# Five rounds instead of six in the first attention's loop, and unread TensorE products in three pauses of the prologues

### What does this kernel compute?

```python
def attention_0(x):                      # x (8, 512, 128), after a layer norm
    q, k, v = split(x @ Wqkv + bqkv)     # each (8, 512, 16, 8)
    scores = einsum('bthd,bshd->bhts', q, k / sqrt(8)) + triu(-10000, 1)
    context = einsum('bhts,bshd->bthd', softmax(scores), v)
    return context.reshape(8, 512, 128) @ Wout + bout

def ffn_0(x):                            # counts of a top-2 gate weigh 8 experts
    _, idx = top_k(x @ gate_w.T + gate_b, 2)
    counts = zeros(8).at[idx.reshape(-1)].add(1.0)
    return einsum('bseh,e->bsh', relu(einsum('bsd,ehd->bseh', x, expert_w) + expert_b), counts) / idx.size

xn = layernorm(x);  x = x + attention_0(xn) + ffn_0(xn)
xn = layernorm(x);  x = x + attention_1(xn) + ffn_1(xn)   # ffn_1: a shared expert and a routed top 2 of 8
```

### What does the change do?

The first attention has five items a group instead of six, all of 1024 elements per partition. Items 0 and 1 are as before; items 2 and 3 take one more block each; the fifth holds the blocks left of both pairs of heads, one half of the item for each pair (`last_maxima`, `last_scores`). The weighing, the context's transposition and the generic work move to other rounds. From the third sequence on the first attention projects queries, keys and values with three products of float16 halves. The transfer of the blank indices is issued in eight parts. TensorE runs products that nobody reads (`keep_busy`): 28 in the prologue of the first attention, 24 and 9 in that of the second. The core of the diff:

```diff
-NI = (6, 8)
+NI = (5, 8)
+QUADS = (3, 4)
-SCORED = (2, 4)
+BUSY = (28, 24, 9)
-GENERIC = ({4: "A"}, {5: "A", 7: "B"})
-CONTEXTS = (3, 3)
-NORM = (3, 4)
+GENERIC = ({2: "A"}, {5: "A", 7: "B"})
+CONTEXTS = (4, 3)
+NORM = (4, 4)
-WEIGH_AT = (1, 0)
+WEIGH_AT = ({0: 1, 1: 2, 3: 0}, {0: 2, 2: 3, 4: 0, 6: 1})
...
+def made(l, n):
+    G, p = divmod(n, NI[l])
+    return 16 * G + 2 * (p + 1) if l == 1 else 12 * G + (2, 4, 6, 8, 12)[p]
+
+def scored(l, n):
+    return 4 * (n + 1) if l == 1 else made(0, n)
...
+        w_halves = (lp[:, 0, 1, :, :].rearrange("p k q -> p (k q)")[:, 0:6 * D].rearrange("p (t s n) -> p t s n", t=3, s=2), w_proj)
...
                 else:
-                    tiles = [t[:, :, 0:P]]
+                    tiles = [t.rearrange("p i (j q) -> p (i j) q", j=2)[:, :, 0:P]]
...
-                    if l == 0 and (G, p) == (8, 0):
+                    if l == 0 and p == 3 and 8 <= G < 16:
                         act.wait_ge(cleared, 5)
+                        few = slice((G - 8) * SLOT_TILES // 8, (G - 7) * SLOT_TILES // 8)
                         with nc.allow_non_contiguous_dma(reason="one index per slot"):
-                            act.dma_start(rows.ap().rearrange("(k p) w -> p k w", p=P)[:, :, ROW - 1:ROW].bitcast(I32),
-                                          spare.unsqueeze(2)).then_inc(d_blank, 16)
+                            act.dma_start(rows.ap().rearrange("(k p) w -> p k w", p=P)[:, few, ROW - 1:ROW].bitcast(I32),
+                                          spare[:, few].unsqueeze(2)).then_inc(d_blank, 16)
...
-                        if l == 0 and p // 2 == 2:
-                            src, dst = src[:, :, 0:2 * P], dst[:, :, 0:2 * P]
...
                         elif p // 2 == 1:
-                            src, dst = pair[:, :, 0:3 * P], dst[:, :, 12:15]
+                            dst = dst[:, :, 11:15]
                         else:
-                            src, dst = pair[:, :, 0:3 * P], dst[:, :, 7:12:2]
+                            dst = mx4[:, G % 2, :, 7:9].rearrange("p (j i) c -> p i j c", i=2)
+                            src = src.rearrange("p h (j q) -> p h j q", j=2)
...
-                    if l == 0 or b < 2:
+                    if b < 2:
                         return False
-                    pe.wait_ge(w_lo_ok, 1)
-                    pe.wait_ge(x_lo_ok, b - 1)
+                    pe.wait_ge(w_lo_ok, l + 1)
+                    if l == 0:
+                        pe.wait_ge(x0_ok, 2 * (b - 1))
+                    else:
+                        pe.wait_ge(x_lo_ok, b - 1)
                     return True
...
                     elif p // 2 == 1:
                         for h in range(2):
-                            block(h, slice(0, 3 * P), slice(3 * P, S), slice(0, 3 * P), **whole).then_inc(a["m_ps"], 1)
-                    else:
+                            block(h, slice(0, P), slice(2 * P, 3 * P), slice(P, 2 * P), **whole)
                         for h in range(2):
-                            block(h, slice(0, P), slice(P, 2 * P), slice(0, P), **whole)
-                        for h in range(2):
-                            block(h, slice(P, 3 * P), slice(2 * P, 3 * P), slice(0, 2 * P), **whole).then_inc(a["m_ps"], 1)
+                            block(h, slice(P, S), slice(3 * P, S), slice(0, 3 * P), **whole).then_inc(a["m_ps"], 1)
...
+                def last_maxima(n, hp):
+                    i, pair = slot_of(n // NI[0]), pair_of("M", 0, n)
+                    if hp == 0:
+                        take_ring("M", n)
+                    else:
+                        pe.wait_ge(a["m_ps"], made(0, n) - 2)
+                    for qb in (1, 2):
+                        at = slice(2 * P * hp + (qb - 1) * P, 2 * P * hp + qb * P)
+                        for h in range(2):
+                            rows = slice(64 * hp + 32 * h, 64 * hp + 32 * h + 32)
+                            last = mm(pair[:, h, at], qst[rows, i, qb * P:(qb + 1) * P], kst[rows, i, 0:P], start=True, stop=True)
+                            if qb == 2:
+                                last.then_inc(a["m_ps"], 1)
+
+                def last_scores(n, hp):
+                    i, pair = slot_of(n // NI[0]), pair_of("S", 0, n)
+                    if hp == 1:
+                        take_ring("S", n)
+                    else:
+                        pe.wait_ge(a["s_ps"], scored(0, n) - 2)
+                    for h in range(2):
+                        rows = slice(64 * hp + 32 * h, 64 * hp + 32 * h + 32)
+                        mm(pair[:, h, 2 * P * hp:2 * P * (hp + 1)], kst[rows, i, 2 * P:3 * P], qst[rows, i, 2 * P:S],
+                           start=True, stop=True).then_inc(a["s_ps"], 1)
+
+                def keep_busy(bank, n):
+                    full = mask_q[:, :, :].rearrange("p k q -> p (k q)") if l == 0 else xsplit[:, 0, (B - 1) * S:B * S]
+                    for _ in range(n):
+                        mm(bank, ident16[:, :], full, start=True, stop=True)
+
                 values(0)
+                keep_busy(banks[0], BUSY[l])
...
                 def turn_ahead(p):
+                    if l == 1 and p == 1:
+                        keep_busy(banks[2], BUSY[2])
...
+                        if l == 0 and p == NI[0] - 1:
+                            if more:
+                                last_maxima(n_max, 0)
+                            if G >= 0:
+                                last_scores(n, 1)
+                            if more:
+                                last_maxima(n_max, 1)
+                            if G >= 0:
+                                last_scores(n, 0)
```

More of the change, by code:

```diff
@@ L62, in generic @@
         table = {(1, "A"): ("v", 1), (2, "A"): ("q", 2), (3, "A"): ("k", 2)}
-        last = {(1, "A"): ("counts", 0), (2, "A"): ("weights0", 0), (3, "A"): ("weights1", 0)}
+        last = {(0, "A"): ("counts", 0), (1, "A"): ("weights0", 0), (2, "A"): ("weights1", 0)}
     else:
@@ L402, in fold_logs @@
                     if b >= 2:
-                        sp.wait_ge(a["s_ps"], SCORED[l] * NI[l] * NG * (b - 1))
+                        sp.wait_ge(a["s_ps"], scored(l, NI[l] * NG * (b - 1) - 1))
                     for half in range(2):
@@ L440, in _ @@
                         sp.wait_ge(a["spilled"], 48 * (b + 2))
-                        sp.wait_ge(a["s_ps"], SCORED[l] * NI[l] * NG * b)
+                        sp.wait_ge(a["s_ps"], scored(l, NI[l] * NG * b - 1))
                         for i in range(NG):
@@ L523, in _ @@
             for n in range(NI[0] * GT):
-                kind = n % NI[0] // 2
+                G, p = divmod(n, NI[0])
+                kind = p // 2
                 t = probs_of(n)
@@ L528, in _ @@
                     tiles = [t[:, h, :].rearrange("p (k q) -> p k q", k=KB)[:, 0:KB:KB - 1, :] for h in range(2)]
+                elif kind == 0:
+                    tiles = [t[:, :, 0:P]]
                 else:
-                    tiles = [t[:, :, 0:P]]
+                    tiles = [t.rearrange("p i (j q) -> p (i j) q", j=2)[:, :, 0:P]]
                 for t in tiles:
                     last = gp.affine_select(out=t, in_=t, compare_op=ALU.is_ge, fill=0.0, base=0,
-                                            pattern=[[0, 2], [1, P]], channel_multiplier=-1)
+                                            pattern=[[0, t.shape[1]], [1, P]], channel_multiplier=-1)
                 last.then_inc(a["sel_ok"], 1)
-                b, step = divmod(n // (NI[0] // 2) - 2 * NG, 5)
-                if 0 <= b < B and n % (NI[0] // 2) == 0 and step < 2:
+                turn, step = divmod(2 * G + p // 3, 5)
+                b = (turn + 2) % B
+                if turn < B and p in (0, 3) and step < 2:
                     cols = slice(b * S, (b + 1) * S)
@@ L541, in _ @@
                     else:
-                        pool.wait_ge(x0_ok, 2 * b + 1)
+                        pool.wait_ge(x0_ok, 2 * turn + 1)
                         gp.tensor_tensor(xsplit[:, 1, cols], xnT[:, cols], xsplit[:, 0, cols], ALU.subtract).then_inc(x0_ok, 1)
@@ L563, in rows_out @@
                 if b == 0:
-                    pool.wait_ge(d_blank, 16 * (1 + SLOT_TILES // 3))
+                    pool.wait_ge(d_blank, 16 * (8 + SLOT_TILES // 3))
                 elif b >= 2:
@@ L853, in attention_scalar @@
                         tiles_out(l, b)
+                    act.wait_ge(wready, 1)
+                    nc.scalar.activation(w_halves[0][:, :, 0, :], wproj[:, 0, :, :], ACT.Copy).then_inc(w_hi_ok, 1)
                     maxima_out(0)
@@ L896, in attention_scalar @@
                         n = NI[l] * G + p
-                        act.wait_ge(a["s_ps"], SCORED[l] * (n + 1))
+                        act.wait_ge(a["s_ps"], scored(l, n))
                         if n >= PSLOTS:
@@ L1160, in maxima @@
                     if l == 0:
-                        dst = mx4[:, G % 2, heads, :]
+                        dst, src = mx4[:, G % 2, heads, :], pair[:, :, :]
```

(51 more changed lines are left out.)

16 lines of the change are left out of this document (7 added, 9 removed).

### Where does the old version spend its time?

One profiled execution on the slowest core, in us unless ns is written; L12 is line 12 of the kernel. 1 busy time (PEld: TensorE's weight loads), 2 busy tenths in 40 slices (PEclk: granted clock), 3 DMA queues, 4 the chain that ended last, 5 costly groups with the idle time before them and its releaser, 6 DMA issues.

```text
span 1169.3 us, 22864 instructions
## 1 busy us (share of the span) xinstructions
PE 1019.6 (87%) x8504; PEld 448.0 (38%) x8504; DVE 873.8 (75%) x1315; ACT 766.0 (66%) x1077; POOL 451.0 (39%) x673
## 2 busy tenths in 40 slices
PE   3788888888877896768989999999999999899996
PEld 2523332333232453622222222222222222699865
DVE  4667766777776598698878888888888761588877
ACT  1146655666665312656868888888888767799985
POOL 2023333334333880130444644242424232177750
PEclk9569998999998898559989999999999999999998
DMA  6302092112200440310120403030303102333335
GB/s 171 117 2 71 23 86 85 54 53 85 85 22 26 127 144 29 98 36 2 37 64 20 118 20 109 15 105 19 101 22 98 28 28 82 112 92 95 92 104 155
DMA packets 98365, 82.88 MB, mean 71 GB/s; under 512 B 22385, under 2 KB 90737, under 8 KB 98257
## 3 DMA queue, kind: packets, MB, share of 16 engines
q1 hardware_dynamic: 78288, 70.92, 21.1%
q0 software_dynamic: 4544, 9.38, 2.4%
q10 hardware_dynamic: 15424, 1.11, 1.6%
HBM read 38.24 MB, written 34.49 MB: 62 GB/s over the span
## 4 chain that ended last, share of the span: by engine, by line
PE 68%; DVE 22%; ACT 3%; issue 3%; ACTq 1%; DMA 1%; SPq 1%; DVEq 0%; POOL 0%
PE av L1644 16%; DVE mx L1176 13%; PE ring L1610 10%; PE ring L1562 8%; PE ring L1598 6%; PE ring L1810 4%; PE misc L1506 4%; PE ring L1752 3%; PE ring L1825 3%; PE misc L1489 2%; DVE parts L1122 1%; PE ring L1786 1%; PE av L1427 1%; PE ring L1571 1%; PE misc L1454 1%
## 5 line engine op out<-in xcount | busy, mean ns | idle before, releaser
L1176 DVE TENSOR_REDUCE mx<-ring 128x2 f32<-128x1024 f32 (+2 forms) x448 | 504.7, 1146 | 130.8 <-PE ring L1562 128.2
L903 ACT ACTIVATE probs<-ring 128x1024 f32<-128x1024 f32 (+1 forms) x448 | 427.8, 963 | 211.2 <-PE ring L1598 111.9
L1644 PE MATMUL av<-probs,wx 128*32 128x512 f32 (+3 forms) x2048 | 237.8, 549 | 3.6 <-ACT av_s L757 1.8
L1598 PE MATMUL ring<-qst,kst 32*128 32x512 f16 (+3 forms) x1024 | 170.9, 353 | 54.3 <-DVE mx L1176 50.7
L532 POOL TENSOR_SCALAR_AFFINE_SELECT probs<-probs 128x256 f32<-128x256 f32 x256 | 101.6, 409 | 261.5 <-ACT probs L903 260.2
L1562 PE MATMUL ring<-kst,qst 32*128 32x128 f16 (+3 forms) x1408 | 172.4, 311 | 7.1 <-DVE mx L1176 6.9
L1610 PE MATMUL ring<-lp,fold 128*64 128x512 f16 x1024 | 162.5, 398 | 0.0
L1562 PEld LDWEIGHTS ring<-kst,qst 32*128 32x128 f16 x1408 | 52.8, 95 | 203.7 <-issue 162.9
L678 POOL DMA_INDIRECT routed_y<-pw,probs x78 | 87.7, 1124 | 46.3 <-DVE pw L1370 23.5
L645 POOL TENSOR_TENSOR big<-big,lp_hi 128x512 f16<-128x512 f32 x32 | 37.8, 1181 | 175.2 <-ACT lp_hi L803 175.1
L1598 PEld LDWEIGHTS ring<-qst,kst 32*128 32x128 f16 x1024 | 43.3, 92 | 112.0 <-DVE mx L1176 97.8
(11 more groups left out here) (226 smaller groups left out, 1479.0 us busy)
## 6 DMA issues: line engine op xcount, KB each, us to landing
qk_parts<-parts SPq DMA_DIRECT2D x48, 256.0 KB, 2.7
qst<-qk_parts SPq DMA_DIRECT2D x64, 128.0 KB, 2.5
kst<-qk_parts SPq DMA_DIRECT2D x64, 128.0 KB, 2.6
probs<-slot_rows SPq DMA_DIRECT2D x39, 130.0 KB, 2.2
slot_rows<-w_rows SPq DMA_DIRECT2D x26, 193.5 KB, 2.7
weight_halves<-lp SPq DMA_DIRECT2D x8, 512.0 KB, 3.0
lp<-lp_hi SPq DMA_DIRECT2D x16, 256.0 KB, 3.8
lp<-big SPq DMA_DIRECT2D x16, 256.0 KB, 4.6
```

Of the source, the lines that this page charges most:

```text
L903: nc.scalar.activation(dst, src, ACT.Exp, scale=1.0 / (QK_SCALE * QK_SCALE)).then_inc(a["exp_ok"], 1)
L1176: vec.tensor_reduce(dst, src, AX.X, ALU.max).then_inc(a["m_ok"], 1)
L1598: return mm(pair[:, h, to], kst[rows[h], i, k], qst[rows[h], i, q], **flags)
L1644: mm(av[32 * j:32 * j + 32, q:q + width], vexp[:, b % 2, kb, HG * g + j, :], t[:, h, at:at + width], start=quad == 0, stop=quad == NI[l] / ...
```

### How fast was the old version?

| what | value |
|---|---|
| time, median of 3 runs (lowest to highest) | 1175.9 us (1168.71 to 1177.81) |
| the profiled execution: time / span | 1171.04 us / 1169.3 us |
| TensorE (PE) busy in the span | 1019.6 us, 87% |
| VectorE (DVE) busy | 873.8 us, 75% |
| ScalarE (ACT) busy | 766.0 us, 66% |
| GpSimd (POOL) busy | 451.0 us, 39% |
| mean granted TensorE clock | 0.923 of full |
| VectorE reduction of 1024 elements per partition, 150 to 480 us | mean 1223 ns |
| ScalarE exponential of 1024 / 512 elements there | mean 1028 / 596 ns |

### What happened to the run time?

New time over old: 0.9551, so faster.

| | before | changed |
|---|---|---|
| time, median (lowest to highest) | 1174.23 us (1168.71 to 1177.81) | 1120.67 us (1119.87 to 1123.66) |
| ratio, 95% interval | 1 | 0.9551 [0.9524, 0.9579] |
| profiled execution: span, mean clock | 1169.3 us, 0.923 | 1119.6 us, 0.942 |

The account below looks back on a forecast made before the run. The first attention's loop was taken as held by TensorE and the ring it shares with VectorE and ScalarE; 1176 us less 25 and 5 gave 1146 us, range 1122 to 1170 us.

Parts of the forecast that it names:

- 25 us from the first attention's loop: First attention's loop, some 32 groups: 0.7 to 0.9 us less per group, 22 to 29 us in all, counted as 25.
- 5 us from the rest: Outside that loop: 5 us subtracted in the sum; half-clock stretches shortening were counted at 3 to 8 us together.
- 0.7 to 0.9 us a group: First attention's loop: saving if half of TensorE's 1.3 us of holes closes and the half-clock stretch disappears in some groups.
- The removed round: First attention's loop: one round of six less saves about 0.1 us a group on VectorE, about as much on ScalarE.
- The half clock: Weighing's 512-column product in the first attention: 1.94 us read as half clock, 0.9 us lost, disappearing in part of the groups.
- The half products: First attention's projections: three half products instead of one full-width product, with the eight-piece index transfer, worth at most 2 us.
- The unread products: Pauses: 28 products, 6 to 8 us, fill 7.18 us; if the clock stays up, half-clock stretches shorten by 3 to 8 us.
- The fear that they run at the half clock and overrun the pauses: Rival: 61 unread products take 30 us against some 15 us of pauses, giving 1190 us; slower by over 1% got 0.08.
- where VectorE permits: Half-clock stretches: VectorE, busy 14.41 to 18.45 us in them, limits the shortening to 3 to 8 us together, not half.

### Why was the prediction right in direction and half the size?

The forecast was 1146 us, as 25 us from the first attention's loop and 5 us from the rest; measured were 1120.67 us, 53.6 us less than before, of which 41 to 43 us come from that loop.

**The main cause.** The largest part of the gain is the new order of TensorE's side work. The context's transposition left the round of the 512-column product of the weighing, and the projections left the round right behind it for one that no other long piece shares. The PSUM bank that transposition, projection and turned maxima use in turn now has a round of rest on either side of the projection. The kernel before with these two moves alone, in its six rounds, took 1149.9 us against 1176.8 us; the changed kernel with them undone took 1151.7 us instead of 1120.7 us. Neither move paid where it was tried alone: the projections moved to round 1 (in the changed kernel it is round 2) gave 1179.4 us against 1173.6 us, the transposition by itself 1177.3 us against 1175.8 us, and the transposition moved with the projections right behind it 1207.7 us against 1173.6 us.

Why the order pays is shown in part. Moving the transposition, with the normalisation that reads it, took VectorE's wait of 1.20 us ahead of the normalisation away, and groups without a projection fell from 9.32 to 8.55 us. That waits for the bank cost time shows in the changed kernel with the old order: behind each projection of queries or keys TensorE waited 0.94 us for VectorE to clear the bank, and the groups with that wait took 9.75 us, the others 8.75 us. In the changed kernel it waited for the bank nowhere in the middle of the loop. For the three six-round kernels that lost, a second explanation stands beside the bank: in each of them the projection shared a round with another piece of side work (a weighing product or the transposition), and in the two kernels that won it shared with none. No run took these two apart.

**The term that was mis-sized: 0.7 to 0.9 us a group.** A group is measured from its first exponential to the next group's. At the full clock, with a projection of queries or keys, it went from 9.57 to 8.31 us, 1.26 us. The forecast took TensorE's busy time as given and let only half of its 1.3 us of idle time close. But in a full-clock group of before VectorE carried 47% of the chain of waits, normalisation and projection halves included, against 30% after, and TensorE's busy time itself fell from 8.42 to 7.75 us. The holes to count were those of the chain: in the trace of before VectorE is idle for 1.20 us until the transposition is done, TensorE for 0.41 us until the bank is clear. In full-clock medians the steps are, for such a group: order 9.57 to 8.95, round removed 8.95 to 8.62, half products 8.62 to 8.31. Twenty groups in the middle of the loop took 203.3 us before and 169.9 us after. By the medians of their kinds an estimate is 14 us for the order, 6 for the round and 5 for the half products, 25 of the 33.4 us; the half clock, below, accounts for the rest.

**The removed round: right in kind, small in size.** It was forecast to save 0.1 us on VectorE in itself, with fewer handovers beside; the step measured 0.38 us in a group without generic work and 0.33 us with queries or keys. The weighing changed its rounds in the same step, so this is the price of both, and that it was the handovers was not isolated. The steps also depend on each other: over the four groups of a sequence, at full-clock medians, the new order gave 2.8 us with six rounds and 4.0 us with five.

**The half clock: right in kind, under-sized.** The forecast read the 512-column product's 1.94 us as run at the half clock and counted on losing that stretch in a part of the groups, some 0.05 to 0.25 us a group on average. The reading was right, and the product read was one of a few such groups: at the full clock it takes 1.06 us. Of the twenty groups, eight met the half clock before, 27.3 us in all, and four after, 13.7 us. Such groups took 11.3 and 4.6 us more than the full-clock medians of their kinds, and one long group behind such a stretch adds 1.7 us before: 8 us, 0.4 us a group. It is not a steady gain of the change: with the new order alone two of the twenty met the half clock, with the unread products left out none. What brings it about was not isolated.

**The half products: under-sized.** At most 2 us were allowed for them and the split index transfer together. Undone, the groups that project queries or keys took 8.62 instead of 8.31 us, which makes 5.6 us over 18 groups, though the whole time, 1123.35 us, can't be told from 1120.67 us.

**The unread products: right.** Forecast were 6 to 8 us of work in a 7.18 us pause and a gain of 3 to 8 us for all three. The 28 of the first prologue took 6.2 us at the full clock, and without all 61 the kernel took 1128.7 us, 6 to 8 us more. The fear that they run at the half clock and overrun the pauses did not come true. The clock still fell to half behind them, from 41 to 75 us, and the gain was small beside the 26 us less at the half clock. VectorE was busy 9.76 of 10 us from 30 to 40 us both before and after, which fits the forecast's limit "where VectorE permits"; no run tested it.

**What stays open.** How much the bank's waits and how much the shared rounds cost in the six-round kernels. The start: in the profiled executions of two kernels with the same prologue the first exponential came 5.5 us earlier than in the changed kernel's, with the clock full for 5 to 6 us longer. The expert stage between the attentions became 2.6 us shorter and no run took its causes apart; the split index transfer and the earlier place of the gate's work were not tried by themselves.

### What carries over to other kernels?

Where several engines hand one scratch bank round, write down in which round each use starts and which engine clears it, and in which round each other long piece of the filling engine's side work is; the order that won here gave the projection a round that no long piece shares, the bank a round of rest on either side of it, and parted the other two long pieces. Such moves can act together: moving the transposition alone made this kernel 0.4% slower, moving the projections alone (one round away from their later place) 0.7% slower, and the right two together 2.4% faster, so a single move that doesn't pay is no evidence against the pair. And compare groups at the same clock, by kind, before averaging: the full-clock groups showed steps of 0.3 us that the whole time hid. A wait can fall into the interval of the group behind the one that caused it.

### What did the runs show of the hardware?

Whether the loop met the half clock varied between kernels whose loop is nearly the same: in the changed kernel four of the twenty groups in the middle of the loop (3 to 22 of 0 to 31) ran partly at 1.2 GHz, without the unread products none, and with full-width projections none, although full-clock groups without projections took 8.17 us in all three. In the six-round kernel with the projection right behind the transposition and right ahead of the turned maxima, where TensorE waited 1.99 us behind each projection of queries or keys, 71.7 us of the twenty groups were at the half clock, more than in any other run.
